# DeepFM on one core: weights issued after the first indices, three slices fetched row by row, and a reordered tail

### What is the reference?

```python
emb = emb_tables[f_idx, x_sparse]          # batch 512, 26 features, 32 wide, 12500 rows each
linear_logit = lin_tables[f_idx, x_sparse].sum(axis=1)
s = emb.sum(axis=1)
fm_logit = 0.5 * ((s * s).sum(axis=-1) - (emb * emb).sum(axis=(1, 2)))
h = jnp.concatenate([emb.reshape(512, 26 * 32), x_dense], axis=1)   # 13 dense
h = jax.nn.relu(h @ W0 + b0)               # 845 -> 1024
h = jax.nn.relu(h @ W1 + b1)               # -> 512
h = jax.nn.relu(h @ W2 + b2)               # -> 256
return jax.nn.sigmoid(linear_logit + fm_logit + (h @ Wout + bout)[:, 0])
```

### What does the change do?

ScalarE waits for the first part of the indices before it issues the weights; the second part is loaded after the single-row indices, and the single-row addresses are computed before the second part's row numbers. The single-row slices become quad 4 of blocks 9, 11 and 13, 384 rows: SyncE issues the first 128 and then 144 more, ScalarE 64 before group 0 and 48 between the groups. The pair gathers of the tail, and their transposes, come one block earlier. The next block's first slice (the pair slice) is multiplied between the bias and the main part of layer two; for that layer one's accumulators of the tail are doubled, and those of the later layers are single. The order of the columns follows on the host.

```diff
-BY_ROW = ((0, 14), (0, 15))
-ACT_ROWS = 32
+BY_ROW = ((4, 9), (4, 11), (4, 13))
+ACT_EARLY = 64
+ACT_BETWEEN = 48
...
+def tail_order():
+
+    order = [(TAIL_SLICE, TAILS[0] // 2)]
+    for b in TAILS:
+        if b % 2 == 1 and b != TAILS[-1]:
+            order.append((TAIL_SLICE, b // 2 + 1))
+        order += [(q, b) for q in range(QUADS) if (q, b) not in BY_ROW]
+    return order
...
-        tail_l0 = [ps1[:, half, 0, 0:P] for half in range(2)]
-        tail_l1 = [ps1[:, 2 + n, 0, 0:H2 // QUARTERS] for n in range(2)]
-        tail_l2 = [ps2[:, n, 0, 0:H3 // QUARTERS] for n in range(2)]
+        tail_l0 = [[ps1[:, 2 * n + half, 0, 0:P] for half in range(2)] for n in range(2)]
+        tail_l1 = ps2[:, 0, 0, 0:H2 // QUARTERS]
+        tail_l2 = ps2[:, 1, 0, 0:H3 // QUARTERS]
...
-            for n, some in enumerate((slice(0, FIRST), slice(FIRST, GATHERS))):
-                sp.dma_start(slot[:, :, some], slots[:, :, some]).then_inc(slot_loaded[n], 16)
+            sp.dma_start(slot[:, :, 0:FIRST], slots[:, :, 0:FIRST]).then_inc(slot_loaded[0], 16)
             sp.dma_start(single_slot[:], single_slots).then_inc(single_slot_loaded, 16)
-            fetch_rows(sp, mybir.EngineType.SP, range(ACT_ROWS, SINGLES))
+            sp.dma_start(slot[:, :, FIRST:GATHERS], slots[:, :, FIRST:GATHERS]).then_inc(slot_loaded[1], 16)
+            fetch_rows(sp, mybir.EngineType.SP, range(P))
+            fetch_rows(sp, mybir.EngineType.SP, range(P + ACT_EARLY, SINGLES - ACT_BETWEEN))
...
             row_ids(0, slice(0, FIRST))
-            row_ids(1, slice(FIRST, GATHERS))
...
+            row_ids(1, slice(FIRST, GATHERS))
...
-                    if (n + 1) % 2 == 0:
-                        turn_pair(n + 1)
+                    if n % 2 == 0 and n + 2 < len(TAILS):
+                        turn_pair(n + 2)
                     turn_tail(n + 1, [0])
...
+                tail_l1_bias(n)
+                if more:
+                    tail_l0_slices(n + 1, [0])
                 tail_l1_all(n)
                 if more:
-                    tail_l0_slices(n + 1, [0, 1, 2])
+                    tail_l0_slices(n + 1, [1, 2])
...
+            act.wait_ge(slot_loaded[0], 16)
             act.dma_start(x_t[PAIR:TAIL, TAIL_SLICE, :], dense_t).then_inc(dense_loaded, 16)
             act.dma_start(w0_sb[0:TAIL, TAIL_SLICE, :], w0[QUADS * P:IN, :]).then_inc(w0_loaded[TAIL_SLICE], 16)
...
-            fetch_rows(act, mybir.EngineType.Activation, range(ACT_ROWS))
+            fetch_rows(act, mybir.EngineType.Activation, range(P, P + ACT_EARLY))
             act.wait_ge(col_loaded, 16)
-            for g in range(len(GROUPS)):
-                activate_group(g)
+            activate_group(0)
+            fetch_rows(act, mybir.EngineType.Activation, range(SINGLES - ACT_BETWEEN, SINGLES))
+            activate_group(1)
```

More of the change, by code:

```diff
@@ L66, in deepfm @@
     FIRST = pair_column(1, GROUPS[1][0] // 2)
+    GROUPED = pair_column(0, 0) + sum(len(g) // 2 * (2 * QUADS + 1) for g in GROUPS)
     M1, M2, M3 = H1 // P, H2 // P, H3 // P
@@ L212, in fetch_rows @@
             queue.wait_ge(first_bytes_ready, 1)
-            for first in range(singles[0], singles[-1] + 1, LOADED):
+            for first in range(singles.start, singles.stop, LOADED):
                 _, at = nc.values_load_multi_w_load_instructions(
-                    first_byte[0:1, first:first + LOADED], engines=[engine], min_val=0,
+                    first_byte[0:1, first:min(first + LOADED, singles.stop)], engines=[engine], min_val=0,
                     max_val=(rows - 1) * ROW_BYTES,
@@ L256, in _ @@
                         gather(gathered[g][q], quad_rows[:, q, b, :], quad_column(g, q, b))
[L257 to L263, removed]
+            for at, (k, b) in enumerate(tail_order(), GROUPED):
+                if k == TAIL_SLICE:
+                    gather(tail_pairs[b - TAILS[0] // 2], pair_rows[:, b, :], at)
+                else:
+                    gather(tail_gathered[b - TAILS[0]][k], quad_rows[:, k, b, :], at)
         @block.vector
@@ L415, in _ @@
                 dve.wait_ge(tail_l2_done, n + 1)
-                nc.vector.scalar_tensor_tensor(r3[:, n, :], tail_l2[n % 2], 0.0, out_weight[:], ALU.max, ALU.mult,
+                nc.vector.scalar_tensor_tensor(r3[:, n, :], tail_l2, 0.0, out_weight[:], ALU.max, ALU.mult,
                                                accum_out=dnn[:, n:n + 1]).then_inc(dnn_ready, 1)
@@ L509, in tail_l0_slices @@
                         for j in range(QUARTERS):
-                            mm = nc.tensor.matmul(in_quarter(tail_l0[half], j), x_t[0:rows_, k, tail_cols[n]],
+                            mm = nc.tensor.matmul(in_quarter(tail_l0[n % 2][half], j), x_t[0:rows_, k, tail_cols[n]],
                                                   quarter(w0_sb[0:rows_, k, :], j)[:, some],
@@ L514, in tail_l0_slices, with tail_l1_bias @@
                             mm.then_inc(tail_l0_done, 1)
+            def tail_l1_bias(n):
+                for j in range(QUARTERS):
+                    nc.tensor.matmul(in_quarter(tail_l1, j), first_one[:], quarter(bias_row[:, 0:H2], j),
+                                     start=True, stop=False, skip_group_check=True)
             def tail_l1_all(n):
-                for j in range(QUARTERS):
-                    nc.tensor.matmul(in_quarter(tail_l1[n % 2], j), first_one[:], quarter(bias_row[:, 0:H2], j),
-                                     start=True, stop=False, skip_group_check=True)
                 for c in range(M1):
@@ L523, in tail_l1_all @@
                     for j in range(QUARTERS):
-                        mm = nc.tensor.matmul(in_quarter(tail_l1[n % 2], j), h1_t[:, n, c, :],
+                        mm = nc.tensor.matmul(in_quarter(tail_l1, j), h1_t[:, n, c, :],
                                               quarter(w1_sb[:, c, :], j), start=False, stop=(c == M1 - 1),
@@ L530, in tail_l2_all @@
                 for j in range(QUARTERS):
-                    nc.tensor.matmul(in_quarter(tail_l2[n % 2], j), first_one[:], quarter(bias_row[:, H2:], j),
+                    nc.tensor.matmul(in_quarter(tail_l2, j), first_one[:], quarter(bias_row[:, H2:], j),
                                      start=True, stop=False, skip_group_check=True)
@@ L535, in tail_l2_all @@
                     for j in range(QUARTERS):
-                        mm = nc.tensor.matmul(in_quarter(tail_l2[n % 2], j), h2_t[:, n, c, :],
+                        mm = nc.tensor.matmul(in_quarter(tail_l2, j), h2_t[:, n, c, :],
                                               quarter(w2_sb[:, c, :], j), start=False, stop=(c == M2 - 1),
@@ L635, in _ @@
                     half = slice(part_ * P, (part_ + 1) * P)
-                    nc.scalar.activation(r1[:, n, half], tail_l0[part_], ACT.Relu).then_inc(r1_ready, 1)
+                    nc.scalar.activation(r1[:, n, half], tail_l0[n % 2][part_], ACT.Relu).then_inc(r1_ready, 1)
                 act.wait_ge(tail_x_ready[n], SLICES)
@@ L643, in _ @@
                 act.wait_ge(tail_l1_done, n + 1)
-                nc.scalar.activation(r2[:, n, :], tail_l1[n % 2], ACT.Relu).then_inc(r2_ready, 1)
+                nc.scalar.activation(r2[:, n, :], tail_l1, ACT.Relu).then_inc(r2_ready, 1)
                 act.wait_ge(zeroed, 3)
@@ L675, in by_gather @@
                     columns.append(x[b, q * per_quad:(q + 1) * per_quad, :].reshape(P))
-        for b in TAILS:
-            if b % 2 == 0:
-                columns.append(x[b:b + 2, QUADS * per_quad:, :].reshape(P))
-            for q in range(QUADS):
-                columns.append(x[b, q * per_quad:(q + 1) * per_quad, :].reshape(P))
+        for k, b in tail_order():
+            if k == TAIL_SLICE:
+                columns.append(x[2 * b:2 * b + 2, QUADS * per_quad:, :].reshape(P))
+            else:
+                columns.append(x[b, k * per_quad:(k + 1) * per_quad, :].reshape(P))
         return np.stack(columns, axis=1)
```

### What does the profiler show before the change?

How to read it: one execution, slowest core, us unless ns; L and a number is a source line. 1 busy time by engine, 2 the same in 40 slices (tenths; PEclk the granted TensorE clock), 3 DMA queues, 4 the chain that set the end, 5 groups by cost and what they waited for, 6 DMA issues and landing times.

```text
span 141.7 us, 5559 instructions
## 1 busy us (share of the span) xinstructions
PE 108.3 (76%) x2260; PEld 100.2 (71%) x2260; DVE 37.8 (27%) x192; ACT 26.4 (19%) x114; POOL 96.9 (68%) x106
## 2 busy tenths in 40 slices
PE   0003796384399999982879998999999889998982
PEld 0003786284399998981879988989898787877871
DVE  0551000000041400000054203353426243625331
ACT  0000400000009132000044332131323131312221
POOL 0577777777777777787777777777787777777300
PEclk9999999969959999999699999999999999999999
DMA  3999993222111101111101111111111111121100
GB/s 75 281 353 395 360 347 52 17 12 14 15 19 14 18 13 19 15 15 15 14 12 19 17 15 19 17 20 19 19 19 19 17 16 19 19 24 14 14 5 0
DMA packets 7209, 8.45 MB, mean 60 GB/s; under 512 B 3024, under 2 KB 5297, under 8 KB 7183
## 3 DMA queue, kind: packets, MB, share of 16 engines
q10 hardware_dynamic: 2921, 6.23, 13.1%
q0 software_dynamic: 3264, 1.73, 10.8%
q1 hardware_dynamic: 998, 0.14, 1.3%
HBM read 8.09 MB, written 0.00 MB: 57 GB/s over the span
## 4 chain that ended last, share of the span: by engine, by line
POOL 66%; issue 22%; DMA 5%; PE 3%; DVE 1%; POOLq 1%; ACT 1%; DVEq 0%
POOL quad_rows L244 61%; POOL pair_rows L244 5%; DMA quad_rows<-table,row_id 3%; DMA slot<-slots 2%; PE ps L524 1%; POOLq L76 1%; PE ps L510 1%; PE ps L536 0%; DVE h_t L400 0%; DVE h_t L411 0%; ACT r L644 0%; ACT r L636 0%; ACT probs L649 0%; PE ps_row L558 0%; DVE r L416 0%
## 5 line engine op out<-in xcount | busy, mean ns | idle before, releaser
L244 POOL DMA_INDIRECT quad_rows<-table,row_id x94 | 89.0, 947 | 28.7 <-issue 28.7
L424 PE MATMUL ps<-x_t,w_sb 128*128 128x128 f32 (+1 forms) x224 | 37.2, 338 | 26.5 <-DVE x_t L295 13.5
L424 PEld LDWEIGHTS ps<-x_t,w_sb 128*128 128x128 f32 (+1 forms) x224 | 34.9, 247 | 28.6 <-issue 23.4
L510 PE MATMUL ps<-w_sb,x_t 128*32 128x128 f32 (+1 forms) x896 | 30.1, 274 | 1.8 <-DVE x_t L358 1.8
L510 PEld LDWEIGHTS ps<-w_sb,x_t 128*32 128x32 f32 (+1 forms) x896 | 23.8, 110 | 3.5 <-DVE x_t L358 3.1
L424 PE MATMUL ps<-h,w_sb 128*128 128x128 f32 x160 | 18.5, 275 | 0.0
L424 PEld LDWEIGHTS ps<-h,w_sb 128*128 128x128 f32 x160 | 18.2, 192 | 0.0
L524 PE MATMUL ps<-w_sb,h_t 128*32 128x128 f32 x512 | 15.6, 274 | 2.5 <-DVE h_t L400 2.5
L524 PEld LDWEIGHTS ps<-w_sb,h_t 128*32 128x32 f32 x512 | 13.5, 110 | 4.7 <-DVE h_t L400 4.7
L295 DVE STREAM_TRANSPOSE x_t<-quad_rows 128x128 f32<-128x128 f32 x12 | 3.7, 312 | 48.7 <-DMA quad_rows<-table,row_id 48.6
L244 POOL DMA_INDIRECT pair_rows<-table,row_id x8 | 7.7, 964 | 6.7 <-DVE row_id L283 4.5
(11 more groups left out here) (71 smaller groups left out, 67.9 us busy)
## 6 DMA issues: line engine op xcount, KB each, us to landing
w_sb<-w ACTq DMA_DIRECT2D x7, 512.0 KB, 9.1
quad_rows<-table SPq DMA_DIRECT2D x224, 0.1 KB
w_sb<-w ACTq DMA_DIRECT2D x2, 1024.0 KB, 13.0
quad_rows<-table,row_id POOLq DMA_INDIRECT x94, 2.8
quad_rows<-table ACTq DMA_DIRECT2D x32, 0.1 KB
w_sb<-w ACTq DMA_DIRECT2D x1, 312.0 KB
pair_rows<-table,row_id POOLq DMA_INDIRECT x8, 3.7
slot<-slots SPq DMA_DIRECT2D x1, 78.0 KB, 4.3
```

What stands on the lines that cost most here:

```text
L244: pool.indirect_dma_start(out=dst, out_offset=None, in_=table, in_offset=bass.IndirectOffsetOnAxis(ap=row_id[:, at:at + 1], axis=0),).then ...
L424: return nc.tensor.matmul(ps_, w[0:rhs.shape[0], k, m * P:m * P + P], rhs, start=start, stop=stop, skip_group_check=True)
L510: mm = nc.tensor.matmul(in_quarter(tail_l0[half], j), x_t[0:rows_, k, tail_cols[n]], quarter(w0_sb[0:rows_, k, :], j)[:, some], start=(i = ...
```

### How long did it take before?

| what | value |
|---|---|
| time, median of 3 runs | 143.45 us |
| profiled execution, its own time / span | 143.55 us / 141.7 us |
| GpSimd | 96.9 us busy, 68% |
| TensorE matmul | 108.3 us busy, 76% |
| VectorE, ScalarE | 37.8 us, 26.4 us busy |
| gathers of quads and pairs | 94 and 8 |
| first index load in the chain | starts 0.75 us, takes 3.21 us |
| first gather starts | 4.98 us |
| SyncE's 224 single-row DMAs | from 9.38 us, for 86.44 us |
| last block, layer two starts on TensorE | 136.04 us |

### What did the forecast say?

GpSimd's gathers were taken to set the time, then the last block's layers. Gathers end 1.7 us earlier, TensorE comes out just behind them, about 1.5 us remain of the gain: 141.9 us expected, 140.8 to 143.7.

### Did it help?

Slower: a run takes 0.82% more time than it did.

The changed kernel is slower: the ratio of its time to that of the kernel before is 1.0082, with a 95% interval of 1.0045 to 1.0119, so 144.7 us against 143.51 us (143.51 x 1.0082). The profiled execution took 144.41 us, its span is 142.6 us (141.7 before).

A forecast was written before the change was run, and what follows sets the result against it.

The forecast's parts named there:

- Gathers 1.7 us earlier: GpSimd's gathers end some 1.7 us earlier: 1.24 us for one gather less, 0.5 us from the first index load.
- the first index load: Index load before the gathers, 3.21 us: without the weights beside it, an estimated 0.5 us less.
- ScalarE's rows and the start of the tail: ScalarE's 64 early rows end at 44.4 us, 48 more at 75.3 or somewhat more; TensorE starts the tail about 87.5.
- The price of a row: ScalarE's issue of single rows: 0.39 us each, from 32 rows in 12.46 us before the change.
- TensorE idle some 3 us: Before group one's second layer TensorE idles some 3 us because ScalarE is still issuing rows; a lower clock follows.
- A tail block of 6.1 us: TensorE's tail: the early slice fills about 0.4 us of waiting, cutting a block from 6.53 to about 6.1 us.
- layer two of the last block start at 134.6 us: End of the tail: TensorE starts this layer near 134.6 us, just behind the earlier gathers, which would allow 134.3.
- The strongest way to the other side: ScalarE's rows delay TensorE 6 us or more, early slice saves nothing: end near 145 us; slower overall given 0.11.

### Why was the prediction wrong?

**The main cause of the measured outcome.** The 48 single-row DMAs that ScalarE issues between the two groups cost about 2.4 us (1.0082 less 0.9918, of 143.51 us), against a kernel that does not fetch those rows at all. With them the kernel is 0.8% slower than before (ratio 1.0082); without them, the rest of the change in place, it is 0.8% faster (0.9918). With them the second layer of the second group starts at 77.41 us instead of 74.66 (73.72 before the change), and the tail at 87.66 instead of 84.92 (83.87 before). They do it in two ways that end at the same time: they occupy ScalarE, which must apply relu to layer one, until 76.93 us; and while they run, the last gather of the group reaches VectorE 1.4 to 2.4 us later (73.24 or 72.29 us against 70.89). TensorE then multiplies the last slice at 1.2 GHz (3.55 us, 2.05 before); without the 48 rows it did so too (3.61 us), but sooner. Holding ScalarE without any row gave 1.0237; issuing the rows but doing that relu on VectorE gave 1.0039, with the tail still at 87.41 us.

That DMAs of different engines meet was to be expected from the Trainium skill, page "DMA: Bandwidth & Descriptors", section "Queues, rings and completion order": the queues of SyncE and ScalarE are rings on the same 16 DMA engines, which take turns between queues. The trace agrees in so far as the landing of that last gather grew, from 1.5 to 1.8 us after the end of its issue to 3.1 to 4.0; on which engine they met it does not show.

**Gathers 1.7 us earlier: right, a little low.** The last gather started 2.17 us earlier: 1.25 us for one gather less, 0.92 us from the first index load, which now runs ahead of the weights and of the second index load (2.29 us instead of 3.21; the prediction had put it at 0.5).

**ScalarE's rows and the start of the tail: right in its numbers, in part by luck.** The prediction let the 64 early rows end at 44.4 us and the 48 others at 75.3 or somewhat more, and the tail start at 87.5. Measured: 45.03, 76.93 and 87.66 us. The price of a row, 0.39 us from the trace of before, was nearly right (26.17 us for 64, 0.41 each), and so was the delay as a whole. But the path was another: the prediction had TensorE idle some 3 us before the second layer of the second group, waiting for ScalarE, and it waited 0.26 us there. Its long wait, 3.29 us, came before the last slice of layer one, for late gathers, and the lower clock fell on that slice. The prediction had no term for late gathers, which alone had nearly the same effect (tail at 87.41 us with all rows issued and the relu moved to VectorE).

**A tail block of 6.1 us: the step that failed.** The prediction let the early slice cut a block from 6.53 to 6.1 us, so that the late tail would be made good and layer two of the last block start at 134.6 us (with its own terms, 87.5, 3.94 us to the first block's layer two as before, and seven times 6.1, that is 134.1). The slice does save 0.3 us: the first blocks took 6.17, 6.29 and 6.19 us, and undoing it alone cost 0.32 us a block. But seven blocks took 45.17 us, 6.45 each, and that layer started at 136.77 us. This 2.2 us is most of the error (141.9 forecast, 144.7 measured). Of the 2.5 us by which seven blocks exceed 6.1 us each, about 0.7 is the base of 6.2; most of the rest lies in three blocks of 6.53, 6.74 and 7.18 us, in which TensorE stopped although no semaphore held it. The prediction took a block to be as short as its work and had no term for these stops; the traces put them down to the supply of instructions (below).

**The strongest way to the other side** was named as ScalarE's rows holding TensorE for 6 us and the early slice saving nothing, with 145 us. The time came near that number, but with 3.8 us of delay and a slice that saved part of what it should; by its own terms, with 3.94 us to the first block's layer two and 7.4 us from the last one to the end as before, that case comes to 147 us.

**What the stops are.** They come in all six kernels that have the change, whole or in part, also without any single-row DMA beside them and also with the early slice undone, and not in the kernel before. Counted in the traces, they lie 128 or 129 weight loads apart, or twice that, at the same weight loads in every run and at matmuls of quite different lines. A weight load and its matmul are two instructions, so this is about every 256 or 512 instructions, which points to the supply of instructions. The DMA records of the same traces bear it out. The profile names a queue "q8 instruction", with 17 transfers of 16 KB in the span, and in the tail one falls between every two of these places. Each of the 48 stops of over 0.1 us in the six traces (TensorE idle before a weight load that waits for no semaphore) ends 1.2 to 1.6 us after such a transfer has ended. In the kernel before, the weight loads at the same places start 1.3 to 3.2 us after theirs, without a stop. The longest stop of the changed kernel, in the timeline of TensorE's weight loads, and a line of its DMA view from 118.5 to 119.5 us (transfers, MB, share); this transfer runs from 118.59 to 119.97 us:

```profile
120.38 0.08 PEld L555 LDWEIGHTS ps_row<-col,part 128*1 128x1 f32 x1
121.36 0.08 PEld L555 LDWEIGHTS ps_row<-col,part 128*1 128x1 f32 x1 [0.89 <-issue]
```

```profile
q8 instruction: 1, 0.02, 8.6%
```

From one of these places to a stop at the next, 3.3 to 4.1 us pass. A block has 233 weight loads, so blocks of 6.1 us would use 128 of them in 3.35 us (an estimate from these counts): that is at the quick end of what the transfers allowed. In the kernel before seven blocks took 48.23 us, 3.79 us for 128, and TensorE waited for gathers and layers instead. This is read from traces; no run gave TensorE fewer instructions or gave them earlier, so how much of the 2.2 us would come back is not shown.

The Trainium skill, page "Runtime: NRT & Kernel Launch", section "Instruction fetch mechanics", has an engine fetch its instructions in blocks of 256 and calls the cost of crossing a block mostly hidden. The spacing and the transfers of 16 KB agree with the block; the stops of up to 0.9 us between weight loads do not agree with "mostly hidden".

### What carries over to other kernels?

An engine that issues many small DMAs is not idle for its other work: count issue time (0.39 us a row here) against the gap in front of its next use, and leave a margin for the gap to close from the other side. Moving the feeding engine forward by 2 us is worth that only if the next engine has slack all along; here TensorE needed 6.45 us for each block that the gathers delivered in about 7.6 us (49 gathers of 1.25 us for eight blocks), but started nearly 4 us late, and never caught up. When an order of small matmuls is made tighter, count its instructions too: the price of a block is not only its work. When two delays end at the same moment, removing one shows little: try them apart and together.

### What did the runs show that had not been expected?

Where the lower clock falls matters as much as that it falls. With ScalarE made to wait between the groups and no rows issued, TensorE stood still for 3.55 us with the granted clock already at the lower level, and then took 10.07 us for 64 matmuls of layer two that take 7.31 at the full clock. With the single rows of block 13 left out altogether, a wait of 1.64 us before the last slice cost nothing (16 matmuls in 2.05 us), while 2.50 us without the 48 rows alone was followed by 3.61 us for the same matmuls, and 2.84 us in the run with the wait by 2.51 us. And the last gather of that group, which landed 1.5 to 1.8 us after the end of its issue with SyncE's rows beside it, took 3.1 to 4.0 us with ScalarE's rows as well, although those 5 rows a microsecond, of 0.1 KB each, move under 1 GB/s (an estimate from 0.39 us a row on each engine).
